# Two-layer attention and FFN block: masked maxima over two neighbouring PSUM banks, joined value products, rearranged side work

### What is the reference?

```python
def attention(x, Wq, bq, Wk, bk, Wv, bv, Wo, bo):   # 16 heads of 8; layer 0: 4 key/value heads
    q, k, v = heads(x @ Wq + bq), heads(x @ Wk + bk), heads(x @ Wv + bv)
    q, k = rotary(q), rotary(k)
    scores = einsum('bhqd,bhkd->bhqk', q, k) / sqrt(8)
    scores = where(causal, scores, -inf)
    attn = softmax(scores)                          # layer 1: e / (sum(e) + 1e-8)
    ctx = einsum('bhqk,bhkd->bhqd', attn, v)
    return merge(ctx) @ Wo + bo
def ffn(x, kernel, bias, a, b):
    return x @ int4(kernel) + bias + (x @ a) @ b
# x: [2, 1024, 128]
x = x + attention_a(layernorm(x)); x = x + ffn(layernorm(x))
x = x + attention_b(layernorm(x)); x = x + ffn(layernorm(x))
```

### What was edited?

The first pass takes its maxima from a ring of four banks in one PSUM tensor (three single banks before). For queries of the second half, the two matmuls of one head write neighbouring banks, and one masked VectorE pass over up to 1,024 columns replaces a masked and a plain one and the later merge. The transposed parts and contexts share the bank of the side work, and ScalarE copies the parts (VectorE before). The value products of a step are issued once at its full width at the end of the step (in two half widths before); the ring of probabilities has three buffers (four before). Side products are followed up in their own step, most of the side table moves by a few steps. In SyncE's program the max rows of a group's second half are sent at step 8 ahead of the next load (at step 9, behind it, before); those of the first half are sent at step 1 (2 before).

```diff
-M_RING = 3
-P_RING = 4
+M_RING = 4
+P_RING = 3
...
-MAX_STEPS = [(7, CHUNK, 4 * P, True), (4, 0, CHUNK, False), (5, 0, CHUNK, False), (6, 0, CHUNK, False),
-             (7, 0, CHUNK, False), (6, CHUNK, 3 * P, True), (5, CHUNK, 2 * P, True), (4, CHUNK, P, True),
-             (3, 0, 4 * P, True), (2, 0, 3 * P, True), (1, 0, 2 * P, True), (0, 0, P, True)]
+MAX_STEPS = [[(KT - 1 - t // 2, 2 * (t % 2) + j // 2, CHUNK * (j % 2), CHUNK if j % 2 == 0 else CHUNK - P * (t // 2))
+              for j in range(J)] for t in range(KT)]
+MAX_STEPS += [[(CT - 1 - t, j, 0, P * (CT - t)) for j in range(J)] for t in range(CT)]
+
+UNITS = [[(MAX_STEPS[t][j][0], MAX_STEPS[t][j][1], j, j + 1, CHUNK + MAX_STEPS[t][j + 1][3]) for j in (0, 2)]
+         if t < KT else [(*MAX_STEPS[t][j][:2], j, j, MAX_STEPS[t][j][3]) for j in range(J)] for t in range(NSTEP)]
+UNITS_BEFORE = [sum(len(units) for units in UNITS[:t]) for t in range(NSTEP + 1)]
+PER_UNITS = UNITS_BEFORE[NSTEP]
...
+def units_with(m):
+
+    G, n = divmod(m, PER)
+    t, j = divmod(n, J)
+    return G * PER_UNITS + UNITS_BEFORE[t] + (j // 2 if t < KT else j) + 1
...
-    place_side(GPB * (_b + 1), 0, 1, _first, (0, 1, 5, 6), (10, 11, 12, 15))
-    place_side(GPB * (_b + 1), 0, 1, _second, (7, 8, 13, 14), (18, 19, 20, 22))
-    place_side(GPL + GPB * (_b + 1), 1, None, _first, (0, 1, 6, 8), ())
-    place_side(GPL + GPB * (_b + 1), 1, None, _second, (5, 7, 11, 12) if _b == 0 else (4, 5, 9, 10), ())
+    place_side(GPB * (_b + 1), 0, 1, _first, (0, 2, 6, 7), (12, 14, 16, 17))
+    place_side(GPB * (_b + 1), 0, 1, _second, (4, 5, 9, 11), (18, 19, 21, 23))
+    place_side(GPL + GPB * (_b + 1), 1, None, _first, (0, 2, 6, 7) if _b == 0 else (0, 1, 6, 8), ())
+    place_side(GPL + GPB * (_b + 1), 1, None, _second, (4, 5, 9, 11) if _b == 0 else (4, 5, 9, 10), ())
+
+
+PARTS_AT, CTX_AT = (8, 1), (10, 3)
...
-        MAX_BANK, S_BANK, O_BANK, X_BANK, T_BANK = 0, M_RING, 5, 6, 7
+        max_banks = ctx.enter_context(nc.psum_tensor("max_banks", [P, M_RING * CHUNK], F32))
+        bank = [max_banks[:, CHUNK * i:CHUNK * (i + 1)] for i in range(M_RING)]
+        bank += [ctx.enter_context(nc.psum_tensor(f"bank{i}", [P, CHUNK], F32)) for i in range(M_RING, 8)]
+        MAX_BANK, S_BANK, O_BANK, X_BANK = 0, M_RING, 6, 7
...
-                    if t == 2 and 0 <= N < GROUPS:
+                    if t == PARTS_AT[1] and 0 <= N < GROUPS:
                         send_max_rows(N, 0)
-                    if t == 8 and 0 <= N < GROUPS - 2:
+                    if t == PARTS_AT[0] and N + 1 < GROUPS:
+                        send_max_rows(N + 1, 1)
+                    if t == PARTS_AT[0] and 0 <= N < GROUPS - 2:
                         load(N + 2)
-                    if t == 9 and N + 1 < GROUPS:
-                        send_max_rows(N + 1, 1)
...
@@ ScalarE: side work at the end of a step, the parts @@
-                if j != 1:
+                if j != J - 1:
                     return
-                kind, l, i = SIDE.get(u - 1, (None, None, None))
+                kind, l, i = SIDE.get(u, (None, None, None))
...
+            def copy_parts(G, c):
+
+                act.wait_ge(parts_psum, halves(G, c))
+                if G > 0:
+
+                    act.wait_ge(max_rows[c], G * 16 * J)
+                nc.scalar.copy(top_partsT[c][:, :], bank[X_BANK][0:J * PARTS, 0:CHUNK // 2].bitcast(BF16)) \
+                    .then_inc(partsT_done, 1)
...
@@ VectorE @@
-                    for j in range(J):
-                        if N + 1 < GROUPS:
-
-                            T, key, w, diagonal = MAX_STEPS[t]
-                            m = (u + NSTEP) * J + j
-                            dst = (top if diagonal else top_lo)[(N + 1) % BUFS]
-                            dve.wait_ge(max_scores, m + 1)
-                            if diagonal:
-                                nc.vector.tensor_tensor_reduce(
-                                    masked[:, m % M_RING, 0:w], bank[MAX_BANK + m % M_RING][:, 0:w],
-                                    causal[:, CHUNK - w:CHUNK], 1.0, LOWEST, ALU.add, ALU.max,
-                                    dst[:, T, j:j + 1]).then_inc(max_done, 1)
-                            else:
-                                nc.vector.tensor_reduce(dst[:, T, j:j + 1], bank[MAX_BANK + m % M_RING][:, 0:w], AX.X,
-                                                        ALU.max).then_inc(max_done, 1)
-                        side(u, j)
+                    for q in range(J):
+                        if N + 1 < GROUPS and q < len(UNITS[t]):
+
+                            T, head, first, last, w = UNITS[t][q]
+                            m = (u + NSTEP) * J + first
+                            at = CHUNK * (m % M_RING)
+                            dve.wait_ge(max_scores, (u + NSTEP) * J + last + 1)
+                            nc.vector.tensor_tensor_reduce(
+                                masked[:, at:at + w], max_banks[:, at:at + w], causal[:, SEQ - w:SEQ], 1.0, LOWEST,
+                                ALU.add, ALU.max, top[(N + 1) % BUFS][:, T, head:head + 1]).then_inc(max_done, 1)
+                        side(u, q)
...
-                    if t == 7 and N + 1 < GROUPS:
-
-                        k = (N + 1) % BUFS
-                        dve.wait_ge(max_done, (N + 1) * PER + (t + 1) * J)
-                        nc.vector.tensor_tensor(top[k][:, CT:KT, :], top[k][:, CT:KT, :], top_lo[k][:, CT:KT, :], ALU.max) \
-                            .then_inc(top_done, 1)
...
@@ TensorE @@
-            def product(u, half):
+            def product(u):
...
-                w = width(t) // 2
-                q0, p0 = CHUNK - width(t) + half * w, half * w
+                w = width(t)
...
-                    ins = nc.tensor.matmul(bank[O_BANK][VW * j:VW * (j + 1), q0:q0 + w], vg[G % BUFS][:, kt, jk, :],
-                                           probs[u % P_RING][:, j, p0:p0 + w], start=(t == C_STEPS[c][0] and half == 0),
-                                           stop=(t == C_STEPS[c][-1] and half == 1))
-                if half == 1:
-                    ins.then_inc(pv_done, 1)
+                    ins = nc.tensor.matmul(bank[O_BANK][VW * j:VW * (j + 1), CHUNK - w:CHUNK], vg[G % BUFS][:, kt, jk, :],
+                                           probs[u % P_RING][:, j, 0:w], start=(t == C_STEPS[c][0]), stop=(t == C_STEPS[c][-1]))
+                ins.then_inc(pv_done, 1)
...
                             if m >= M_RING:
-                                pe.wait_ge(max_done, m - M_RING + 1)
+                                pe.wait_ge(max_done, units_with(m - M_RING))
...
-                        if j % 2 == 1 and PV_LAG <= u < GROUPS * NSTEP + PV_LAG:
-                            product(u - PV_LAG, j // 2)
+                    if N == GROUPS and u < GROUPS * NSTEP + PV_LAG:
+                        product(u - PV_LAG)
...
                     if u in SIDE:
                         b = side_bank(u)
                         pe.wait_ge(*x_left[b])
                         x_left[b] = use(*SIDE[u], b)
+                    if PV_LAG <= u < GROUPS * NSTEP:
+                        product(u - PV_LAG)
```

More of the change, by code:

```diff
@@ L140 @@
     _first, _second = PER_BATCH * _b + 1, PER_BATCH * _b
-    place_side(GPB * (_b + 1), 0, 1, _first, (0, 1, 5, 6), (10, 11, 12, 15))
-    place_side(GPB * (_b + 1), 0, 1, _second, (7, 8, 13, 14), (18, 19, 20, 22))
-    place_side(GPL + GPB * (_b + 1), 1, None, _first, (0, 1, 6, 8), ())
-    place_side(GPL + GPB * (_b + 1), 1, None, _second, (5, 7, 11, 12) if _b == 0 else (4, 5, 9, 10), ())
+    place_side(GPB * (_b + 1), 0, 1, _first, (0, 2, 6, 7), (12, 14, 16, 17))
[3 more added lines that the diff above has]
+PARTS_AT, CTX_AT = (8, 1), (10, 3)
+assert not any(u % NSTEP in PARTS_AT + CTX_AT for u in SIDE if u >= 0 and u < GROUPS * NSTEP)
 QUANTISE = NSTEP
@@ L189, in hybrid @@
         ident16 = sb("ident16", [P, P], BF16)
-        causal = sb("causal", [P, CHUNK])
+        causal = sb("causal", [P, SEQ])
         minus_half = sb("minus_half", [P, CT])
@@ L204, in hybrid @@
         top = [sb(f"top{k}", [P, KT, J]) for k in range(BUFS)]
-        top_lo = [sb(f"top_lo{k}", [P, KT, J]) for k in range(BUFS)]
-        masked = sb("masked", [P, M_RING, CHUNK], BF16)
+        masked = sb("masked", [P, M_RING * CHUNK], BF16)
         rest = sb("rest", [P, 2, CT, J])
@@ L213, in hybrid @@
         attn = sb("attn", [P, KT, BATCH * DIM])
-        bank = [ctx.enter_context(nc.psum_tensor(f"bank{i}", [P, CHUNK], F32)) for i in range(8)]
-        MAX_BANK, S_BANK, O_BANK, X_BANK, T_BANK = 0, M_RING, 5, 6, 7
-        assert S_RING == 2 and J % S_RING == 0
+        max_banks = ctx.enter_context(nc.psum_tensor("max_banks", [P, M_RING * CHUNK], F32))
+        bank = [max_banks[:, CHUNK * i:CHUNK * (i + 1)] for i in range(M_RING)]
+        bank += [ctx.enter_context(nc.psum_tensor(f"bank{i}", [P, CHUNK], F32)) for i in range(M_RING, 8)]
+        MAX_BANK, S_BANK, O_BANK, X_BANK = 0, M_RING, 6, 7
```

(105 more changed lines are left out.)

6 lines of the change are left out of this document (removed).

### What did one profiled run look like?

One profiled execution on the slowest core, in us unless ns is written; L12 is line 12 of the kernel. 1 busy time (PEld: TensorE's weight loads), 2 busy tenths in 40 slices (PEclk: granted clock), 3 DMA queues, 4 the chain that ended last, 5 costly groups with the idle time before them and its releaser, 6 DMA issues.

```text
span 671.0 us, 14234 instructions
## 1 busy us (share of the span) xinstructions
PE 569.9 (85%) x5186; PEld 238.5 (36%) x5186; DVE 486.8 (73%) x1652; ACT 399.0 (59%) x913; POOL 247.0 (37%) x424
## 2 busy tenths in 40 slices
PE   4003799799999999999689999999679999999975
PEld 2001333233333443443223443443223444334334
DVE  3672988688888877878558877778558878888213
ACT  3010167467677668667456668668456667676851
POOL 6253484122212245585302245585302233212123
PEclk9555989799999999999979999999979999999995
DMA  8421222010101001120201011130201011100001
GB/s 178 122 96 72 61 61 72 28 47 2 46 10 40 14 34 33 47 80 30 82 13 71 13 62 33 62 91 26 82 18 71 10 64 34 68 8 2 3 1 31
DMA packets 17845, 32.15 MB, mean 48 GB/s; under 512 B 1744, under 2 KB 12656, under 8 KB 16048
## 3 DMA queue, kind: packets, MB, share of 16 engines
q1 hardware_dynamic: 16992, 30.41, 14.1%
q10 hardware_dynamic: 784, 0.84, 0.6%
HBM read 19.32 MB, written 7.34 MB: 40 GB/s over the span
## 4 chain that ended last, share of the span: by engine, by line
PE 69%; DMA 11%; DVE 8%; ACT 7%; SPq 2%; issue 2%; POOL 1%; ACTq 0%; DVEq 0%
PE bank L951 23%; PE bank L998 20%; PE bank L1006 15%; DMA qg<-top_partsT 5%; ACT probs L668 4%; PE bank L878 3%; PE bank L929 2%; DVE masked L848 2%; PE bank L872 2%; DMA rot<-rot 2%; PE bank L914 2%; DMA kg<-scratch_k 2%; DVE top_lo L853 2%; DMA scratch_q<-qk_parts 1%; ACT xn L595 1%
## 5 line engine op out<-in xcount | busy, mean ns | idle before, releaser
L668 ACT ACTIVATE probs<-bank 128x512 f32<-128x512 f32 (+3 forms) x768 | 337.8, 491 | 178.7 <-PE bank L998 176.1
L848 DVE CUSTOM_DVE_ANT_0 masked<-bank,causal 128x256 bf16<-128x256 f32 (+3 forms) x512 | 228.4, 485 | 99.5 <-PE bank L1006 97.8
L1006 PE MATMUL bank<-kg,qg 125*128 125x512 bf16 (+3 forms) x768 | 247.0, 335 | 48.9 <-DMA kg<-scratch_k 44.3
L998 PE MATMUL bank<-qg,kg 128*128 128x512 bf16 (+3 forms) x768 | 244.8, 334 | 27.5 <-DMA qg<-top_partsT 24.1
L951 PE MATMUL bank<-probs,vg 128*32 128x256 f32 (+3 forms) x3072 | 204.8, 339 | 3.4 <-ACT ctxT L638 1.1
L561 POOL TENSOR_SCALAR_AFFINE_SELECT probs<-probs 128x512 f32<-128x512 f32 x128 | 81.3, 635 | 289.6 <-ACT probs L668 289.6
L853 DVE TENSOR_REDUCE top_lo<-bank 128x1 f32<-128x512 f32 x256 | 163.5, 683 | 28.9 <-PE bank L1006 28.8
L998 PEld LDWEIGHTS bank<-qg,kg 128*128 128x128 bf16 x768 | 72.3, 98 | 166.3 <-ACT probs L668 105.9
L1006 PEld LDWEIGHTS bank<-kg,qg 125*128 125x128 bf16 x768 | 76.0, 99 | 90.4 <-issue 48.8
L951 PEld LDWEIGHTS bank<-probs,vg 128*32 128x32 f32 x3072 | 60.7, 108 | 126.6 <-issue 96.8
L848 DVE DVE_READ_ACCUMULATOR2_ANT top<- 128x1 f32 x512 | 41.6, 81 | 0.0
(11 more groups left out here) (65 smaller groups left out, 364.6 us busy)
## 6 DMA issues: line engine op xcount, KB each, us to landing
qg<-scratch_q SPq DMA_DIRECT2D x16, 576.0 KB
kg<-scratch_k SPq DMA_DIRECT2D x24, 192.0 KB
rot<-rot SPq DMA_DIRECT2D x32, 128.0 KB, 2.4
scratch_k<-qk_parts SPq DMA_DIRECT2D x8, 384.0 KB, 2.6
scratch_q<-qk_parts SPq DMA_DIRECT2D x8, 384.0 KB, 2.8
turn<-in_tables SPq DMA_DIRECT2D x4, 512.0 KB
qg<-top_partsT SPq DMA_DIRECT2D x128, 3.0 KB
kg<-scratch_k SPq DMA_DIRECT2D x24, 48.0 KB
```

Of the source, the lines that this page charges most:

```text
L668: nc.scalar.activation(probs[u % P_RING][:, j, 0:width(t)], bank[score_bank(e)[0]][:, 0:width(t)], ACT.Exp, scale=SCALE).then_inc(exp_done, 1)
L848: nc.vector.tensor_tensor_reduce(masked[:, m % M_RING, 0:w], bank[MAX_BANK + m % M_RING][:, 0:w], causal[:, CHUNK - w:CHUNK], 1.0, LOWEST, ...
L998: nc.tensor.matmul(bank[sbank][:, 0:w], kg[k][:, jk, P * kt:P * (kt + 1)], qg[k][:, j, q0:q0 + w], start=True, stop=True).then_inc(scores, 1)
L1006: nc.tensor.matmul(bank[MAX_BANK + m % M_RING][:, 0:mw], qg[k1][0:MAX_ROW, j, P * T:P * (T + 1)], kg[k1][0:MAX_ROW, jk, key:key + mw], sta ...
```

### What were the times without the change?

| | |
|---|---|
| median of three | 673.91 us (673.19 to 679.66) |
| span of the profiled execution | 671.0 us |
| PE busy | 569.9 us (85%) |
| DVE (VectorE) busy | 486.8 us (73%) |
| ACT (ScalarE) busy | 399.0 us (59%) |
| POOL (GpSimd) busy | 247.0 us (37%) |
| chain that ended last | PE 69%, DMA 11%, DVE 8%, ACT 7% |
| loads of a group, layer 0 | qg 576.0 KB, kg three times 48.0 KB |
| loads of a group, layer 1 | qg 576.0 KB, kg three times 192.0 KB |

### Did it help?

Slower: a run takes 28.5% more time than it did.

The changed kernel takes 866.6 us (median of four, 864.84 to 869.71) against 675.45 us for the kernel before on the same chip: a ratio of 1.2854, 95% interval 1.2785 to 1.2924. The profiled execution has a span of 865.0 us (671.0 before). Some executions of a kernel fall into a slower state with a lower granted clock; ratios are taken from the others alone, and so are the times given for the run with ScalarE's follow-up moved.

A forecast was written before the change was run, and what follows sets the result against it. Bound by TensorE inside a group, and at its start by what the sync queue has landed. 674 + 131 (load waits) + 29 (clock) + 26 (joined products) - 3 (VectorE) = 857 us, range 795 to 895.

The forecast's parts named there:

- The main cause: SyncE's queue: the next load goes out behind step 8's max rows, so TensorE waits at the next group's step 0.
- The length of a wait: At group starts: 7.8 us in 6 layer-0 groups, 12.9 us in 8 layer-1 groups, 150 us; +131 us net.
- The waits that the old kernel already had: Like waits for loads in the kernel before: 19 us, taken off the 150 us.
- The clock: After such a wait, granted clock 0.50 for about 5 us: near 2.4 us lost, 12 times more, +29 us.
- Joined products: In each step: 0.23 us of gaps saved, but four scores wait on a ring of two banks; +26 us.
- VectorE relieved: VectorE has fewer passes and copies, but is off the path except in the first pass: -3 us.

### Why was the prediction right, and which of its terms were off?

**The main cause, right in mechanism and size.** The prediction said that a group's load would go out too late, because SyncE now issues it behind the writes of max rows. SyncE issues its DMAs in program order, and a wait in its program holds up all behind it: the profile has the load at 252.89 us, right behind the last of the max rows. The change put the load behind the max rows of step 8, which exist only once TensorE, GpSimd and ScalarE have come so far; before, the load stood ahead of that wait and so ran as early as step 2. The changed kernel has 14 waits of TensorE at group starts, 148.1 us in all. With the load put ahead of the max rows again and all else left, the kernel took 719.1 instead of 866.6 us; with the load put behind them in the old kernel, that took 837.4 us, in one execution, instead of 674.7 us. The two directions give 147.5 and 163 us; the change costs 191 us in all.

**The length of a wait, right in total, partly by luck.** The prediction set the duration of a load against the work left when it starts, 3.9 us, and came to 7.8 us a wait in layer 0 and 12.9 us in layer 1, 150 us in all. Measured are 5.7 to 8.3 us and 11.2 to 14.3 us. Two errors cancel in the total: a load of layer 1 took 17.3 to 18.7 us until TensorE went on, not 16.8 us, and in five of the 14 groups, those with more work in their last steps, 6.0 to 6.4 us of work were left and not 3.9. The waits that the old kernel already had, which the prediction took off, are 24.1 us, not 19: it has a third wait for DMAs, of 4.64 us, ending at 124.67 us, which the sum left out. So waits went up by 124 us, not 131.

**The clock, right.** After the wait that ended at 264.8 us the profile grants 0.50 of full speed, the 1.2 GHz level, for over 3 us (264.8 to 268), then 0.80 on average over the next 2 us. The prediction put 2.4 us on each such spell of low clock, 29 us for 12 more waits. Between the changed kernel with the load put ahead of the max rows and the changed kernel as it is lie 147.5 us (719.1 and 866.6), of which 122 us are waits (25.8 and 148.1). The 25 us left, 2.1 us for each of the 12, are put down to the clock; no run isolates it. The Trainium skill describes a like case in "TensorE: Matmul & The Clock Gate", section "HAM oscillation — how this bites in real kernels": a loop that waits for a DMA in every tile starts every tile with the clock throttled, and loses half of the throttled time. The 0.50 granted from 264.8 to 268 us agrees as to the throttled start.

**Joined products, right in mechanism, too dear in the changed kernel.** The prediction said that the join saves 0.23 us a step but leaves the scores waiting for ScalarE to empty the two score banks, +26 us in all. Joined alone, in the old kernel, the products' busy time fell from 204.8 to 166.0 us, 0.20 us a step, TensorE's waits for the exponentials between 110 and 640 us rose from 2.6 to 24.2 us, and the kernel took 24.5 us more (699.2 against 674.7). In the changed kernel with the load put ahead, splitting the products again gave back only 14.6 us (719.1 to 704.5), so costs of this kind do not simply add.

**What failed: the assumption that nothing but the load, the clock and the joined products was on the path.** Without the late load and its clock the prediction's sum gives 674 + 26 - 3, some 697 us; with the load put ahead of the max rows the chip gave 719.1. As the join costs only 14.6 us there, some 33 us of that kernel stand for no term of the sum. Two parts of them are known. (a) The max rows at step 8 hold up not only the load but, in the pass ahead of the first group, a swap of rotary halves as well: it was issued at 88.76 us, where the old kernel had it out by 82.7, and TensorE then stood 5.15 us. With SyncE's order as before in both places the kernel took 713.7 us, 4 to 5 us less, and the wait was gone. The prediction had looked for what stands behind the moved wait only inside the groups. (b) Contexts, parts and side products now share one bank, and with the load put ahead TensorE waits 15.3 us for VectorE to empty it (8.5 us with the products split too), where the old kernel has no such wait in that stretch. This is read from the trace; it was not isolated, since no bank is free to undo it. A rival for (b), that ScalarE follows up side products too early and stands still, was tried: moved a step later its waits shrank and the kernel took 718.0 and 727.8 us, no gain against 719.1. What the rest comes from stays open: with the load put ahead and the products split, the changed kernel still took 29.8 us more than the old one (704.5 against 674.7), and (a) and (b) cover about half of it. Neither the moved side work nor ScalarE's copies of the parts, 18.3 us of busy time, were undone alone.

**VectorE relieved, -3 us: smaller than forecast.** VectorE has 32 us less busy time (486.8 to 454.7): the maxima take 373.0 us instead of 391.9 (one pass over 1,024 columns takes 1.22 us, a masked and a plain one over 512 took 0.69 and 0.68 us), and the merge of 8.8 us and the copies of the parts of 12.9 us are gone from it. In the time only the first pass shows it, where no second pass runs beside it: it took 27.0 us instead of 28.2, and 28.2 with the products joined alone.

The errors partly cancel, and to that extent it is luck that 857 us came out near 866.6: against the kernel with the load put ahead, the prediction had about 9 us too much for waits (131 against 122) and 4 us for the clock (29 against 25), and 22 us too little for the rest (697 against 719.1). Taken apart, the loss is 153 us for SyncE's order (866.6 against 713.7) and some 39 us for all else (713.7 against 674.7), of which the joined products are 14.6 to 24.5 us, by the kernel in which they are split or joined.

### What carries over to other kernels?

When a wait is moved within the program of an engine that issues DMAs, list everything behind it: each later DMA now leaves no sooner than that wait, and the question is how many steps are left before its data are used, against the duration of the transfer in the trace. A prefetch belongs ahead of any wait on the current iteration's results. To overlap a DMA with compute, the Trainium skill has the general rule in "DMA: Bandwidth & Descriptors", section "Rules for kernel authors": "Issue the DMA early, do compute, wait on its semaphore late". Here loads of some 12 and 18 us were hidden or not by the order of two statements.

Fewer and larger instructions on TensorE do not pay if the pieces were what covered another engine's latency: here the join cost 24.5 us in the old kernel. Before joining, count the banks in the ring and ask what fills the time until the first one is free.

### What did the runs show of the hardware that was not expected?

A group's load moves at only 74 GB/s with a DMA share of 0.18 where it runs alone in layer 0 (257.0 to 264.8 us), and at 80 GB/s with 0.19 in layer 1:

```profile
457.50:468.00 10.50, 0.00 (x0) 0.00 (x0) 0.00 (x0) 0.00 (x0) 0.00 (x0) 0.50 0.19 80
```

0.18 and 0.19 of 16 engines are 2.9 and 3.0 engines. The same section of the Trainium skill, "Rules for kernel authors" in "DMA: Bandwidth & Descriptors", says that an outermost dimension smaller than 16, such as a broadcast of c copies, confines a DMA to at most c engines; the loads here have a broadcast of three copies outermost, and the measured share agrees with three. Whether another layout would shorten the load was not tried.

The granted clock fell to 0.50 in a wait of 7.88 us and came back within about 5 us of work after it. So a wait costs more than its length: from the start of one group to that of the next it took 42.8 us (222.4 to 265.2) with a wait of 7.88 us in it and a spell of low clock at its start, and 32.6 us (203.4 to 235.9) for the same group with the load put ahead of the max rows.
